# A block of adaptive context and routed FFN on one core: the first context by a scan, joint steps for lags 12 to 15, `down`, scatter and store in halves, and a new step order

## The diff under test

1. **First context.** `SCANNED` goes; the context of round 0 is made as in the other rounds, by DVE's scan and two ACT copies. `ctx_t` and what builds it are removed, and `xt:0` is transposed with the plain identity.
2. **Joint lags.** For lags 12 to 15 one step `duo:r.k` does two rounds (r - 1 and r): three PE passes of twice the width into one bank, one DVE product, one POOL addition. It waits for both rounds' `mod` and `gated`. Eight joint steps replace sixteen `unit` steps.
3. **Head.** `WARM` is (7, 0, 0). The four issues of `bn1` move from SP's queue to ACT's, behind `Wsoma`.
4. **Halves.** `PARTS` = (2, 2, 2, 2): `down`, `scatter` and the store of each round are two steps of half the tiles. Each half of `down` has a bank of its own, each half of `scatter` two, each half of the store is 256 KB.
5. **Order.** `ORDER` is a new table of the same kinds of steps. POOL's unit additions now wait for the first product of their round ahead of the wait for the former addition.

The diff, cut to its core ("..." marks what is left out; of the table a line or two stand):

```diff
-SCANNED = (1, 2, 3)
+PAIRED = (12, 13, 14, 15)
+PARTS = (2, 2, 2, 2)
...
-WARM = (5, 1, 4)
+WARM = (7, 0, 0)
...
-decay:0 turn_b:0 powers:0 turn_a:0 context:0 decays:0 xt:0 soft:0 xt:1 rw:0 turn_c:0 turn_d:0 h1:0 h1:1
+decay:0 powers:0 xt:0 decays:0 turn_b:0 context:0 xt:1 turn_a:0 h1:0 soft:0 plus_beta:0 rw:0 context:1 turn_c:0
...
+def rounds_of(step):
+
+    return (step[1] - 1, step[1]) if step[0] == "duo" else (step[1],)
...
-            for g in range(BT):
-                sp.dma_start(bn1[g * HN:(g + 1) * HN, :], col(b_n1)).then_inc(bn1_in, 16)
...
+                for k in range(PARTS[r]):
+                    step = ("scatter", r, k)
+                    sp.wait_ge(read(step), reads_after(step))
+                    sp.dma_start(places(y_dram, r, k), places(x_nat, r, k)).then_inc(y_out, 16)
...
+                elif kind == "duo":
+                    n = PRODS.index(step)
+                    pool.wait_ge(read(step), reads_after(step))
+                    if add_before(step):
+                        pool.wait_ge(acc_done, ADDED[add_before(step)])
+                    for p in rounds_of(step):
+                        first = ("unit", p, 0)
+                        pool.wait_ge(read(first), reads_after(first))
+                    dst = two_lagged(part(ctx_acc, r - 1, 2), k, shift=1)
+                    nc.gpsimd.tensor_tensor(dst, dst, two_packed(prod[:, n % NP, :], k), ALU.add).then_inc(acc_done, 1)
...
+            for g in range(BT):
+                act.dma_start(bn1[g * HN:(g + 1) * HN, :], col(b_n1)).then_inc(bn1_in, 16)
...
+                elif kind == "duo":
+                    for p in rounds_of(step):
+                        dve.wait_ge(read(("wg", p, 0)), reads_after(("wg", p, 0)))
+                    n = PRODS.index(step)
+                    if n >= NP:
+                        dve.wait_ge(acc_done, ADDED[PRODS[n - NP]])
+                    nc.vector.tensor_tensor(two_packed(prod[:, n % NP, :], k), two_packed(slot(step), k),
+                                            two_gated(r - 1, k), ALU.mult).then_inc(read(step), 1)
...
-                elif kind == "context":
-                    pe.wait_ge(x_in[r], 16)
-                    pe.wait_ge(ctx_tab, 1)
-                    for n in range(tiles(r)):
-                        last = nc.tensor.matmul(dst[:, n * P:(n + 1) * P], x_nat[:, BEFORE[r] * QT + n, :], ctx_over_t,
-                                                start=True, stop=True)
...
+                elif kind == "duo":
+                    for p in rounds_of(step):
+                        pe.wait_ge(split_done, p + 1)
+                    pe.wait_ge(lo_tab, k // TG + 1)
+                    to = two_packed(dst, k)
+                    parts = ((decayed_lo, mod_hi), (decayed_hi, mod_lo), (decayed_hi, mod_hi))
+                    for i, (w, m) in enumerate(parts):
+                        src = two_lagged(m[:, :, :].rearrange("p r n -> p (r n)"), k)
+                        last = nc.tensor.matmul(to, w[:, k, :], src, start=(i == 0), stop=(i == len(parts) - 1))
```

More of the change, by code:

```diff
@@ L59 @@
 ORDER = """
-decay:0 turn_b:0 powers:0 turn_a:0 context:0 decays:0 xt:0 soft:0 xt:1 rw:0 turn_c:0 turn_d:0 h1:0 h1:1
-context:1 table:0.0 table:0.1 wg:0 mod:0 gated:0 table:0.2 split:0 low:0 table:0.3 wg:1 gated:1 early:0
-soma:0 unit:0.0 plus_beta:0 unit:0.3 unit:0.11 ffn_w:0 nat:0.1 mod:1 unit:0.4 split:1 unit:0.7 unit:0.10
-nat:0.0 turn_f:0 unit:0.2 xt:2 unit:0.5 turn_e:0 unit:0.15 h1:2 context:2 state:0.0 unit:0.1 low:1 unit:0.8
-unit:0.9 early:1 state:0.1 wg:2 gated:2 unit:1.0 nat:1.0 unit:0.14 carry:0.1 unit:0.12 unit:1.8 nat:1.1
@@ L65 @@
-unit:1.2 mod:2 early:2 unit:1.4 unit:0.6 state:1.1 carry:0.0 unit:1.10 unit:1.1 unit:0.13 back:0.0 state:1.0
-unit:1.3 back:0.1 sum:0 split:2 low:2 carry:1.1 unit:1.7 nat:2.1 unit:1.5 xt:3 context:3 unit:2.0 unit:2.2
-gate:0 soma_gate:0 back:1.1 unit:1.11 nat:2.0 carry:1.0 unit:1.13 unit:1.6 unit:1.12 unit:1.9 h1:3 out:0.0
-back:1.0 unit:2.15 unit:2.6 unit:1.15 stats:0.0 mod:3 unit:1.14 sum:1 unit:2.13 unit:2.1 state:2.1 split:3
-out:0.1 wg:3 stats:0.1 low:3 soma:1 gated:3 var:0 unit:2.7 unit:2.4 unit:3.0 unit:2.14 unit:3.3 unit:3.5
@@ L70 @@
-unit:2.5 state:2.0 unit:3.9 early:3 unit:2.11 gate:1 soma_gate:1 unit:2.8 soma:3 score:0 unit:3.8 nat:3.1
-unit:2.12 unit:3.10 unit:3.4 out:1.0 carry:2.1 stats:1.0 unit:2.9 normed:0 unit:3.14 unit:2.3 plus_beta:1
-state:3.1 carry:2.0 bc:0 tie:0 soma:2 out:1.1 unit:2.10 pick:0 back:2.1 carry:3.1 unit:3.7 unit:3.1 nat:3.0
-unit:3.15 back:2.0 sum:2 stats:1.1 var:1 unit:3.11 gather:0 back:3.1 turn_pick:0 unit:3.2 state:3.0 up:0.0
-gate:2 up:0.1 score:1 normed:1 soma_gate:2 residual:0 bc:1 carry:3.0 tie:1 pick:1 unit:3.13 down:0 unit:3.6
@@ new lines @@
+wg:0 mod:0 gated:0 h1:1 table:0.0 ffn_w:0 split:0 low:0 table:0.1 mod:1 table:0.2 table:0.3 wg:1 gated:1
+turn_d:0 plus_beta:1 unit:0.0 unit:0.3 early:0 unit:0.6 unit:0.4 xt:2 soma:0 h1:2 context:2 unit:0.8 split:1
+unit:0.1 mod:2 plus_beta:2 low:1 xt:3 unit:0.7 context:3 unit:0.11 wg:2 unit:0.9 gated:2 nat:0.1 unit:1.0
+duo:1.14 unit:1.7 duo:1.15 unit:1.4 nat:0.0 state:0.1 unit:0.2 duo:1.12 unit:1.11 state:0.0 early:1 wg:3
+unit:1.10 unit:0.10 gated:3 unit:1.5 unit:1.3 unit:0.5 nat:1.1 turn_f:0 duo:1.13 nat:1.0 turn_e:0 split:2
@@ new lines @@
+carry:0.0 carry:0.1 h1:3 low:2 state:1.1 unit:1.2 early:2 unit:2.0 unit:1.8 back:0.1 state:1.0 unit:1.1 back:0.0
+sum:0 carry:1.1 carry:1.0 mod:3 split:3 unit:1.9 unit:1.6 nat:2.0 unit:2.11 low:3 unit:2.2 soma_gate:0 gate:0
+back:1.1 unit:3.0 unit:2.7 duo:3.14 out:0.0 unit:3.5 nat:2.1 unit:2.4 unit:2.6 stats:0.0 unit:3.9 back:1.0
+early:3 state:2.0 sum:1 out:0.1 soma:1 unit:2.10 var:0 duo:3.13 unit:3.10 nat:3.0 stats:0.1 state:2.1 gate:1
+unit:3.4 soma_gate:1 unit:3.8 soma:2 unit:3.3 score:0 unit:2.1 unit:2.3 bc:0 unit:3.7 unit:2.9 nat:3.1 carry:2.1
@@ new lines @@
+carry:2.0 unit:3.6 tie:0 normed:0 back:2.0 soma:3 pick:0 out:1.1 unit:2.5 duo:3.15 stats:1.1 gather:0 state:3.0
+up:0.1 up:0.0 residual:0 duo:3.12 unit:2.8 sum:2 var:1 unit:3.11 out:1.0 back:2.1 state:3.1 unit:3.1 turn_pick:0
+carry:3.0 stats:1.0 carry:3.1 unit:3.2 gate:2 back:3.1 normed:1 score:1 bc:1 tie:1 soma_gate:2 down:0.0 sum:3
+pick:1 back:3.0 down:0.1 out:2.0 gather:1 scatter:0.0 stats:2.0 scatter:0.1 out:2.1 gate:3 residual:1 up:1.1
+up:1.0 stats:2.1 var:2 soma_gate:3 score:2 out:3.1 bc:2 tie:2 var:3 turn_pick:1 stats:3.1 normed:2 pick:2
```

151 lines of the change are left out of this document (74 added, 77 removed).

## The computation

```python
ctx = causal_ema(x, tau_ctx)                       # h = alpha*h + x over the 32 steps
gated = x * sigmoid(concat[x, ctx] @ Wg.T + bg)
h1 = gelu(x @ Wn1.T + bn1)
mod = 0.5 + sigmoid(h1 @ Wn2.T + bn2)              # 128 branches d
traces[d] = causal_ema(gated * mod[..., d], tau_raws[d])
temporal = sum over d of traces[d] * softmax(blend)[d]
out = (gelu(x @ Wsoma.T + bsoma) * sigmoid(temporal @ Wtemp.T + btemp)) @ Wout.T
y = layernorm(out) * gamma + beta
# routed FFN: per sequence the 16 of 32 steps with the highest y @ w_router
update = sigmoid(score) * (gelu(y[picked] @ W1 + b1) @ W2 + b2)
result = x + scatter_add(y, picked, update)
```

## Baseline

| | |
|---|---|
| median of 3 runs | 182.54 us (182.26 to 183.22) |
| span of the profiled execution | 180.8 us (first to last instruction) |
| PE busy | 169.3 us, 94% |
| PE weight loads busy | 128.1 us, 71% |
| DVE busy | 131.8 us, 73% |
| POOL busy | 130.9 us, 72% |
| ACT busy | 93.9 us, 52% |
| mean granted clock of PE | 0.993 |

### Profiler output for the unedited kernel

The page is one execution under the profiler, slowest core; times in us unless marked ns, Lnnn a source line. Parts: engine busy times, 40 slices in busy tenths (PEclk is TensorE's granted clock), DMA queues, the critical chain, the costliest instruction groups (busy, mean ns, idle before and its releaser), DMA issues.

```text
span 180.8 us, 3266 instructions
## 1 busy us (share of the span) xinstructions
PE 169.3 (94%) x1122; PEld 128.1 (71%) x1122; DVE 131.8 (73%) x197; ACT 93.9 (52%) x160; POOL 130.9 (72%) x137
## 2 busy tenths in 40 slices
...
GB/s 119 170 257 187 4 0 0 0 2 4 0 2 0 4 0 0 4 0 0 0 0 4 0 2 0 4 0 0 2 4 0 2 115 5 0 120 0 116 0 116
DMA packets 12751, 5.60 MB, mean 31 GB/s; under 512 B 2848, under 2 KB 12608, under 8 KB 12736
## 3 DMA queue, kind: packets, MB, share of 16 engines
...
...
HBM read 3.30 MB, written 2.10 MB: 30 GB/s over the span
## 4 chain that ended last, share of the span: by engine, by line
PE 70%; DVE 8%; issue 7%; POOL 6%; ACT 4%; DMA 2%; ACTq 1%; POOLq 0%; DVEq 0%
PE ring L1060 25%; PE ring L1044 4%; PE ring L1017 4%; PE ring L1122 4%; PE ring L996 4%; PE ring L1018 4%; PE ring L1033 4%; DVE ring L780 2%; DMA prod<-in_L_cond_Wsoma_dram 2%; PE ring L1106 2%; PE ring L1075 2%; PE ring L1067 2%; PE ring L1050 2%; POOL small L481 2%; PE ring L1024 2%
## 5 line engine op out<-in xcount | busy, mean ns | idle before, releaser
L469 POOL TENSOR_TENSOR ctx_acc<-ctx_acc,prod 128x832 f32<-128x832 f32 (+14 forms) x60 | 78.6, 1321 | 27.3 <-DVE prod L825 23.6
L825 DVE TENSOR_TENSOR prod<-ring,gm 128x832 f32<-128x832 f32 (+14 forms) x60 | 40.0, 686 | 10.7 <-PE ring L1060 9.0
L1060 PE MATMUL ring<-mod_hi,decayed_lo 128*128 128x320 f32 (+11 forms) x96 | 31.3, 380 | 0.8 <-DVE mod_nat L801 0.4
L1060 PE MATMUL ring<-mod_hi,decayed_hi 128*128 128x320 f32 (+11 forms) x96 | 27.0, 335 | 0.0
L1060 PE MATMUL ring<-mod_lo,decayed_hi 128*128 128x320 f32 (+11 forms) x96 | 26.9, 335 | 0.0
L1060 PEld LDWEIGHTS ring<-mod_hi,decayed_lo 128*128 128x128 f32 x96 | 16.5, 189 | 11.7 <-issue 7.8
L812 DVE TENSOR_TENSOR state<-ring,blend_w 128x1024 f32<-128x1024 f32 x16 | 18.8, 1218 | 1.0 <-PE ring L1033 0.9
L1060 PEld LDWEIGHTS ring<-mod_lo,decayed_hi 128*128 128x128 f32 x96 | 17.6, 189 | 1.3 <-issue 0.4
L1060 PEld LDWEIGHTS ring<-mod_hi,decayed_hi 128*128 128x128 f32 x96 | 17.6, 189 | 1.0
L1122 PE MATMUL ring<-w_sb,gm 128*128 128x128 f32 x128 | 15.0, 275 | 0.0
L1122 PEld LDWEIGHTS ring<-w_sb,gm 128*128 128x128 f32 x128 | 14.6, 192 | 0.0
(11 more groups left out here) (170 smaller groups left out, 333.5 us busy)
## 6 DMA issues: line engine op xcount, KB each, us to landing
x_nat<-in_x_dram SPq DMA_DIRECT2D x4, 512.0 KB, 4.8
out_dram<-x_nat SPq DMA_DIRECT2D x4, 512.0 KB, 3.2
...
bn<-in_L_cond_bn_dram SPq DMA_DIRECT2D x4, 0.1 KB, 3.3
...
```

The source lines that it names most:

```text
L469: nc.gpsimd.tensor_tensor(dst, dst, packed(prod[:, n % NP, 0:width(r)], r, k), ALU.add).then_inc(acc_done, 1)
L825: nc.vector.tensor_tensor(dst, packed(slot(step), r, k), lagged(gated(r), r, k), ALU.mult).then_inc(read(step), 1)
L1060: last = nc.tensor.matmul(to[:, c], w[:, k, :], src[:, c], start=(i == 0), stop=(i == len(parts) - 1))
```

## Forecast, written ahead of the run

PE was taken to set the pace from about 10 us to its last down at 173.7. Gains 2.1 + 1.5 + 0.4 + 0 = 4.0 us cut the span from 180.78 to 176.8; plus 1.76 carried over, 178.5 us (175.9 to 181.8).

## On the chip

New time over old: 0.976, so faster.

| | before | after |
|---|---|---|
| median of 4 runs each, same chip | 182.88 us (182.26 to 183.36) | **178.51 us** (178.05 to 179.06) |
| ratio, 95% interval | | **0.976** (0.973 to 0.980) |
| span of the profiled execution | 180.78 us | 176.7 us (its own time 178.72) |
| span start to unit 0.0's first pass | 25.30 | 27.09 |
| from there to the last eviction of `down` | 148.47 | 144.61 |

Forecast was 178.5, with 24.7 for the first of the three stretches. The total came, the parts did not: the head became 1.8 us longer instead of 0.6 shorter, and the long stretch lost 3.9 us, where 1.3 were counted (1.5 of joint lags less 0.2 of moved steps).

The account below looks back on a forecast made before the run.

Parts of the forecast that it names:

- moved steps: Steps changing sides of unit 0.0 (soma:0 behind; ffn_w, mod:1 ahead): net 0.2 us more work left after it.
- Tail: After the last down pass: half-size down, scatter and store overlap, gaining 2.1 us (bounds 1.4 to 2.3).
- Joint lags: Lags 12 to 15 of two rounds done together save 1.5 us of PE time (bounds 1.2 to 2.0).
- Head: Up to unit 0.0: starts at 24.7 instead of 25.30, counted as 0.4 us gained (bounds -2.5 to 2.0).
- rival (a): Head: PE's clock rises early after 14 warm-up passes, everything there 0.8 us sooner, 177.7 us; chance 0.2.
- rival (b): Head: PE's clock rises only in the middle of wg:0, what follows 2.5 us late, 181.0 us; chance 0.15.
- Contention of DVE with POOL: Head: POOL's plus_beta:1 delays w_lo to 23.2 and low:0 to 24.4; without it the total is 0.8 us lower.
- Long stretch: Unit 0.0 to unit 2.0, new order: same PE work, waits not growing, 0 us counted (bounds -3.9 to +1.6).
- (c): From 45 to 125, PE waits for banks all along, idle 7%, costing 5.6 us: 184.1 us; chance 0.1.
- (d): Tail: halves bring nothing because residual:3 or stores are late; tail stays 7.0 us, time 180.6 us; chance 0.1.
- The sign for (c): Long stretch: the prediction is wrong if PE's busy share between 45 and 125 falls below 96%.
- The sign "unit 0.0 later than before": End of head: the prediction is wrong if unit 0.0 starts later than before (25.30).

Follow-up runs that it names:

- e3: Changed kernel with down, scatter and store of each round in one piece again; 180.93 us, ratio 0.988 to the kernel before.
- e1: Changed kernel with 11 more warm-up passes on PE after turn_b, where PE stood idle; 179.69 us, ratio 0.979 to the kernel before.
- e5: Changed kernel with each joint lag again two single lags, beside each other or up to three steps apart; 188.47 us, ratio 1.027 to the kernel before.
- e11: Changed kernel with beta additions 0 and 1 waiting for DVE's fourth dec_lo, round 1's x third on SP's queue, 4 more warm-up passes; 175.75 us.
- b1: Kernel before, old step order, with round 0's context by scan, bias loads on the other queue, x1 earlier, 7 warm-up passes; 186.96 us, ratio 1.023.
- b2: b1 with down, scatter and store of all four rounds in halves, old order; 185.64 us, ratio 1.016 to the kernel before.

## Review

### Why the prediction was right in sum, point by point

**Tail: right.** 2.0 us against 2.1. Evictions of 0.42, additions of 0.66 each, the second store's packets right behind the first's: the working held piece by piece, and e3 gives it back: its span is 2.4 us longer, 1.8 of it in the tail. The rest is 0.4 of a later `gated:1` (29.94, a dec_lo step of 1.90 us beside POOL) and 0.2 between there and the last eviction, where the wait of 0.39 stands; neither was counted in the forecast.

**Joint lags: right as a term of PE.** 1.7 against 1.5 (bounds 1.2 to 2.0). What the forecast did not see is that they also take a load off the ring of three products.

**Head: wrong, -2.0 instead of +0.4** (unit 0.0 at 27.09 instead of 24.7, and the 0.2 of moved steps; within the bounds that were given, -2.5 to 2.0). Two steps failed. First, x1 was to be there at 8.6 and `wg:0` to start at 13.3 with passes of 0.45; x1 came at 9.29, PE stood 2.49 us, and the rate, which had risen early as in rival (a), was low again until 18.2, as in rival (b). The forecast let the rate rise at 11.3; the run of `xt:1` and `turn_a` from 9.29 to 12.5 ended still at half, and `wg:0` started at 14.92. I had treated the rise as final and given (a) and (b) as alternatives; both happened in one head. Second, I took unit 0.0's start for the end of the head. The head ends twice, for PE at unit 0.0 and for DVE at `gated:1`, and e1 showed 2.4 us gained at the one and nothing at the other. Rival (b)'s time of 181.0 rested on the same mistake, besides leaving the long stretch at 0.

**Contention of DVE with POOL: right in kind, wrong in place.** I let it hold up `w_lo` (to 23.2) and `low:0`. In the changed kernel's profiled execution it cost only some 0.3 us (dec_lo's first step 0.95 us): POOL had done both additions by 23.56, before most of DVE's chain. That hangs on when the two meet: in e3 and e5, with the same head, the step took 1.90 and 2.33 us. In e1 DVE came 3 us earlier and POOL's second addition lasted until 26.67, and there `w_lo` and `low:0`, the steps that I had named, were held up (1.45 and 2.06 us), and one dec_lo step more than both (2.89). The rule that I cited of the Trainium skill ("GPSIMD Engine Reference", section "1. Specifications") says that DVE instructions with two SBUF inputs contend with GpSimd. The runs agree: the dec_lo step that met the addition took 2.89 us in e1, those that did not 0.68; e11, which places POOL's additions beside products that read one operand from PSUM, shows these at their own length (1.21 us for 1024 elements).

**Long stretch: wrong, about 2.3 us gained instead of 0.** I had bounded the gain at 1.6 by PE's idle time in the busy columns of the earlier trace rows. These understate it: a pass's modelled end hides short waits. Taking the distance from start to start and subtracting each form's median, there are between 3.0 and 4.1 us of gaps over 0.2 us between unit 0.0 and the last `down` before, and 1.4 to 2.6 us after, by how passes are sorted into forms. The difference, 0.7 to 2.2 us, and the joint lags' 1.7 make 2.4 to 3.9 of the 3.9 us that the stretch lost: most of it, and all of it only at the upper end. b1 and b2 say that neither the scan nor the halves bring it (148.6 each). What is left is the new order with its joint lags; joint lags in the old order were not tried, so how much is due to either is not settled.

**Rivals (c) and (d)** did not happen. The sign for (c), PE's share between 45 and 125, is above 99%. The sign "unit 0.0 later than before" did come, and the total was still right: an error of 2.4 in the head and one of 2.3 in the stretch cancelled. e1 shows what stands behind this: with `wg:0` at full rate its three parts are the forecast's (24.67, then 147.1 to the last eviction where 147.2 were forecast, then 5.0), and the 147.1 hold a wait of 2.23 us for `gated:1` that the forecast did not have, made up for elsewhere in the stretch. In the changed kernel the same moment of `gated:1` is reached by a slower PE instead. Nobody had worked out when `gated:1` would end, or what the order would save behind it, so the right total is luck in these two terms; the tail and the joint lags were right by their working.

The chances do not add up either. Forecast, (a), (d) and nearly all of (b) come to as much as 0.90 where 0.81 was given for faster, and (c)'s 0.1 cannot yield both 0.09 within 0.5% and 0.10 slower.
